# Row maxima of a causal attention as paired half-height products

### What does this kernel compute?

```python
scores = jnp.einsum('bhqd,bhkd->bhqk', Q, K) / jnp.sqrt(jnp.float32(d_k))
scores = jnp.where(causal, scores, -jnp.inf)
attn = jax.nn.softmax(scores, axis=-1)
out = jnp.einsum('bhqk,bhkd->bhqd', attn, V)
```

### What does the change do?

The first pass keeps three of the six part products (48 rows in place of 96). Its operands stand twice, in partitions 0 to 47 and, in new tiles, in 64 to 111, and two jobs are issued as a pair, one on each half of the rows. The first pass gets four banks, and the accumulator one: its four groups are copied out as each ends its first query block, by five copies a head in place of two. All pairs of a round stand after its fourth score tile, and they are spread over 0.92 of the rounds in place of 0.88. A head is loaded by 13 transfers in place of 7.

```diff
+    PAIRED = len(jobs) // 2
     R, T = len(rounds), 4 * len(rounds)
 
-
-    work = [sum(job[2] for job in jobs[:j + 1]) for j in range(len(jobs))]
-    job_end = [sum(w <= work[-1] * min(1.0, (g + 1) / R / 0.88) for w in work) for g in range(R)]
-    FS, NS, NE = 3, 3, 8
-
-    COPIES = (max(i for i, tiles in enumerate(rounds) if any(t[1] < 4 for t in tiles)), R - 1)
-    LOADED = 7 * DMA
+    work = [sum(job[2] for job in jobs[:2 * j + 2]) for j in range(PAIRED)]
+    pair_end = [sum(w <= work[-1] * min(1.0, (g + 1) / (2 * R) / 0.92) for w in work) for g in range(2 * R)]
+    FS, NS, NE = 4, 3, 8
+
+    FIRST_END = [4 * p + 3 for p in range(4)]
+    READS = 5
+    LOADED = 13 * DMA
...
+        q_upper = sb("q_upper", [P, 3, S], BF16)
+        k_upper = sb("k_upper", [P, 3, S], BF16)
...
-        acc_ps = ps("acc_ps", [P, 2, BANK])
+        acc_ps = ps("acc_ps", [P, BANK])
...
+                sp.dma_start(q[0:2 * HD], q_parts[n][0:2]).then_inc(full, DMA)
+                sp.dma_start(k[0:2 * HD], k_parts[n][0].partition_broadcast(2)).then_inc(full, DMA)
+                sp.dma_start(q[2 * HD:3 * HD], q_parts[n][0]).then_inc(full, DMA)
+                sp.dma_start(k[2 * HD:4 * HD], k_parts[n][1].partition_broadcast(2)).then_inc(full, DMA)
+                sp.dma_start(qu[64:64 + 2 * HD], q_parts[n][0:2]).then_inc(full, DMA)
+                sp.dma_start(ku[64:64 + 2 * HD], k_parts[n][0].partition_broadcast(2)).then_inc(full, DMA)
+                sp.dma_start(qu[64 + 2 * HD:64 + 3 * HD], q_parts[n][0]).then_inc(full, DMA)
+                sp.dma_start(ku[64 + 2 * HD:64 + 3 * HD], k_parts[n][1]).then_inc(full, DMA)
+                sp.dma_start(q[3 * HD:5 * HD], q_parts[n][1:3]).then_inc(full, DMA)
                 sp.dma_start(q[5 * HD:6 * HD], q_parts[n][0]).then_inc(full, DMA)
+                sp.dma_start(k[4 * HD:5 * HD], k_parts[n][0]).then_inc(full, DMA)
                 sp.dma_start(k[5 * HD:6 * HD], k_parts[n][2]).then_inc(full, DMA)
                 sp.dma_start(v_cols[:, h.slot], v_cols_dram[n]).then_inc(full, DMA)
...
-            def first_job(h, j):
-
-                qt, k0, width, diagonal, _ = jobs[j]
-                pe.wait_ge(first_read, h.past(J, max(0, j - FS + 1)))
-                done = pe.matmul(first_ps[:, j % FS, 0:width], q_rows[0:ROWS, h.slot, qt * P:(qt + 1) * P],
-                                 k_rows[0:ROWS, h.slot, k0:k0 + width], start=True, stop=diagonal is None)
-                if diagonal is not None:
-                    done = pe.matmul(first_ps[:, j % FS, diagonal:diagonal + P], ident_bf[:, :], mask_first[:, :],
-                                     start=False, stop=True)
-                done.then_inc(first_ready, 1)
+            def first_pair(h, i):
+
+                pe.wait_ge(first_read, h.past(J, max(0, 2 * i + 1 - FS + 1)))
+                for upper in range(2):
+                    j = 2 * i + upper
+                    qt, k0, width, diagonal, _ = jobs[j]
+                    q, k, row = ((q_rows, k_rows, 0), (q_upper, k_upper, 64))[upper]
+                    done = pe.matmul(first_ps[:, j % FS, 0:width], q[row:row + 3 * HD, h.slot, qt * P:(qt + 1) * P],
+                                     k[row:row + 3 * HD, h.slot, k0:k0 + width], start=True, stop=diagonal is None)
+                    if diagonal is None:
+                        done.then_inc(first_ready, 1)
+                for j in (2 * i, 2 * i + 1):
+                    diagonal = jobs[j][3]
+                    if diagonal is not None:
+                        pe.matmul(first_ps[:, j % FS, diagonal:diagonal + P], ident_bf[:, :], mask_first[:, :],
+                                  start=False, stop=True).then_inc(first_ready, 1)
...
             def times_v(h, g):
 
+                if g == 0:
+                    pe.wait_ge(acc_read, h.at(READS, 1))
+                elif g - 1 in FIRST_END:
+                    pe.wait_ge(acc_read, h.at(READS, 2 + FIRST_END.index(g - 1)))
                 for p, (kt, c, start, _) in enumerate(rounds[g]):
-                    if kt == 0 and c in (0, S // BANK - 1):
-                        pe.wait_ge(acc_read, h.at(2, 1 + c // 4))
                     pe.wait_ge(exp_ready, h.at(T, NS + 4 * g + p + 1))
-                    pe.matmul(acc_ps[32 * p:32 * p + VW, c // 4, start:BANK], v_cols[:, h.slot, kt, :],
+                    pe.matmul(acc_ps[32 * p:32 * p + VW, start:BANK], v_cols[:, h.slot, kt, :],
                               exps[:, (4 * g + p) % NE, start:BANK], start=kt == 0, stop=kt == 4 * c + 3,
                               tile_position=(0, 32 * p)).then_inc(pv_done, 1)
...
-            def job_if_due(h, j, due):
-
-                if due:
-                    first_job(h, j)
-                return j + due
+            def pairs_due(h, i, due):
+
+                for n in range(i, due):
+                    first_pair(h, n)
+                return max(i, due)
 
             def step(h, last):
 
-                n, j = h.next(1), len(jobs) + 1 if last else 0
+                n, i = h.next(1), PAIRED + 1 if last else 0
                 if not last:
                     pe.wait_ge(loaded[n.slot], n.filled(LOADED))
                 for g in range(R):
-                    if j == len(jobs):
+                    if i == PAIRED:
                         turn_maxima(n)
-                        j += 1
+                        i += 1
                     if g + 1 == R and not last:
                         pe.wait_ge(shift_stored, n.past(2 * DMA, 2 * DMA))
                     m, t0 = (h, 4 * g + 4) if g + 1 < R else (n, 0)
-                    for i in range(4):
-                        j = job_if_due(n, j, j < job_end[g])
-                        if i == 2:
+                    for t in range(4):
+                        if t == 2:
                             times_v(h, g)
-                            j = job_if_due(n, j, j < job_end[g])
                         if g + 1 < R or not last:
-                            scores(m, t0 + i)
-                    while j < job_end[g]:
-                        j = job_if_due(n, j, True)
+                            scores(m, t0 + t)
+                    if i < PAIRED:
+                        i = pairs_due(n, i, pair_end[2 * g + 1])
...
-            def exponentials(h, g):
+            def exponentials(h, g, copies=nothing):
                 for t, (_, _, start, _) in enumerate(rounds[g], 4 * g):
                     act.wait_ge(second_ready, h.at(T, t + 1))
                     act.wait_ge(pv_done, h.at(T, t + 1))
                     nc.scalar.activation(exps[:, t % NE, start:BANK], second_ps[:, t % NS, start:BANK],
                                          ACT.Exp, scale=HD ** -0.5).then_inc(exp_ready, 1)
+                    if t % 4 == 2:
+                        copies()
 
             def step(h, last):
                 for g in range(R):
                     if g + 1 < R:
-                        exponentials(h, g + 1)
+                        exponentials(h, g + 1, lambda: copy_out(h, g))
                     elif not last:
-                        exponentials(h.next(1), 0)
-                    if g in COPIES:
+                        exponentials(h.next(1), 0, lambda: copy_out(h, g))
+                    else:
                         copy_out(h, g)
 
             def copy_out(h, g):
-                s = COPIES.index(g)
-                act.wait_ge(out_stored[s], h.past(4 * DMA, 0))
-                act.wait_ge(pv_done, h.at(T, NE + 4 * g + 4))
-                nc.scalar.copy(out_t[:, s, :], acc_ps[:, s, :]).then_inc(acc_read, 1)
+                if g in FIRST_END:
+                    p = FIRST_END.index(g)
+                    act.wait_ge(out_stored[0], h.past(4 * DMA, 0))
+                    act.wait_ge(pv_done, h.at(T, NE + 4 * g + p + 1))
+                    nc.scalar.copy(out_t[32 * p:32 * p + VW, 0, :], acc_ps[32 * p:32 * p + VW, :]).then_inc(acc_read, 1)
+                elif g == R - 1:
+                    act.wait_ge(out_stored[1], h.past(4 * DMA, 0))
+                    act.wait_ge(pv_done, h.at(T, NE + 4 * g + 4))
+                    nc.scalar.copy(out_t[:, 1, :], acc_ps[:, :]).then_inc(acc_read, 1)
...
                 for j, (qt, _, width, _, piece) in enumerate(jobs):
-                    dve.wait_ge(first_ready, h.at(J, j + 1))
+                    if j % 2 == 0:
+                        dve.wait_ge(first_ready, h.at(J, j + 2))
                     nc.vector.reduce_max(piece_max[:, qt, piece:piece + 1], first_ps[:, j % FS, 0:width],
                                          AX.X).then_inc(first_read, 1)
```

More of the change, by code:

```diff
@@ L181, in load @@
                 q, k, n, full = q_rows[:, h.slot, :], k_rows[:, h.slot, :], h.index, loaded[h.slot]
[L182 to L185, removed]
+                qu, ku = q_upper[:, h.slot, :], k_upper[:, h.slot, :]
+                sp.dma_start(q[0:2 * HD], q_parts[n][0:2]).then_inc(full, DMA)
[7 more added lines that the diff above has]
```

(22 more changed lines are left out.)

### What does the profiler show before the change?

The page is one execution under the profiler, slowest core; times in us unless marked ns, Lnnn a source line. Parts: engine busy times, 40 slices in busy tenths (PEclk is TensorE's granted clock), DMA queues, the critical chain, the costliest instruction groups (busy, mean ns, idle before and its releaser), DMA issues. The chain is left out here.

```text
span 6529.1 us, 101602 instructions
## 1 busy us (share of the span) xinstructions
PE 5865.2 (90%) x29700; PEld 2741.1 (42%) x29700; DVE 4215.3 (65%) x6934; ACT 2697.6 (41%) x5424; POOL 1252.0 (19%) x681
## 2 busy tenths in 40 slices
PE   7699999999997886999999999979897989678889
PEld 3223333333333552233333333336554555466655
DVE  5688787877862236887878878622345632798832
ACT  1046666666673221566666666732221111000011
POOL 1598700000000112000000000001131100577710
PEclk9789999999998997899999999989998999777799
DMA  6412200000002123000000000021101110000011
GB/s 182 123 57 79 67 19 30 17 30 21 27 4 89 55 83 122 23 23 29 18 30 17 30 24 24 4 82 50 48 10 54 39 47 29 27 20 19 20 37 32
DMA packets 216345, 283.99 MB, mean 43 GB/s; under 512 B 17186, under 2 KB 188196, under 8 KB 207140
## 3 DMA queue, kind: packets, MB, share of 16 engines
q1 hardware_dynamic: 198180, 246.14, 12.1%
q0 software_dynamic: 4064, 25.18, 1.1%
q10 hardware_dynamic: 13600, 6.56, 0.3%
HBM read 183.19 MB, written 94.11 MB: 42 GB/s over the span
## 5 line engine op out<-in xcount | busy, mean ns | idle before, releaser
L351 DVE TENSOR_REDUCE a_piece_max<-a_first_ps 128x1 f32<-128x512 f32 (+3 forms) x4608 | 2676.2, 640 | 643.5 <-PE a_first_ps L244 397.5
L323 ACT ACTIVATE a_exps<-a_second_ps 128x512 f32<-128x512 f32 (+3 forms) x4608 | 2243.0, 566 | 1306.1 <-PE a_second_ps L257 809.1
L241 PE MATMUL a_first_ps<-a_k_rows,a_q_rows 96*128 96x512 bf16 (+3 forms) x4608 | 1730.7, 379 | 129.9 <-DMA a_v_cols<-v_cols 98.3
L257 PE MATMUL a_second_ps<-a_q_rows,a_k_rows 98*128 98x512 bf16 (+3 forms) x4608 | 1557.6, 365 | 41.1 <-ACT a_exps L323 27.5
L270 PE MATMUL a_acc_ps<-a_exps,a_v_cols 128*32 128x512 f32 (+3 forms) x9216 | 1213.6, 572 | 0.0
L241 PEld LDWEIGHTS a_first_ps<-a_k_rows,a_q_rows 96*128 96x128 bf16 x4608 | 449.7, 98 | 1410.7 <-DVE a_piece_max L351 1060.4
L257 PEld LDWEIGHTS a_second_ps<-a_q_rows,a_k_rows 98*128 98x128 bf16 x4608 | 444.5, 98 | 589.0 <-ACT a_exps L323 332.0
L888 POOL MEMSET m_spread<- 16x256 f32 x2 | 0.6, 302 | 3038.0 <-POOLq L1960 3038.0
L1034 PE MATMUL f_up_ps<-f_xt,f_wi 128*128 128x512 f32 x896 | 406.7, 597 | 9.8 <-DMA f_bias_out<-in_L_ffn_down_bias_dram 9.8
L1045 PE MATMUL f_y_ps<-f_wd,f_act_t 128*128 128x256 f32 x1792 | 392.1, 379 | 0.0
L1045 PEld LDWEIGHTS f_y_ps<-f_wd,f_act_t 128*128 128x128 f32 x1792 | 338.3, 190 | 46.5 <-issue 1.9
(11 more groups left out here) (216 smaller groups left out, 5322.0 us busy)
## 6 DMA issues: line engine op xcount, KB each, us to landing
v_cols<-p_v_tiles SPq DMA_DIRECT2D x16, 1024.0 KB, 7.1
a_v_cols<-v_cols SPq DMA_DIRECT2D x32, 512.0 KB
f_raw<-x SPq DMA_DIRECT2D x32, 512.0 KB, 4.5
q_parts<-p_parts SPq DMA_DIRECT2D x32, 384.0 KB, 2.7
k_parts<-p_parts SPq DMA_DIRECT2D x32, 384.0 KB, 2.8
a_q_rows<-q_parts SPq DMA_DIRECT2D x32, 384.0 KB
a_k_rows<-k_parts SPq DMA_DIRECT2D x32, 384.0 KB
x<-f_y SPq DMA_DIRECT2D x24, 512.0 KB, 3.2
```

What stands on the lines that cost most here:

```text
L241: done = pe.matmul(first_ps[:, j % FS, 0:width], q_rows[0:ROWS, h.slot, qt * P:(qt + 1) * P], k_rows[0:ROWS, h.slot, k0:k0 + width], start ...
L257: done = pe.matmul(second_ps[:, slot, start:BANK], k_rows[0:ROWS + 2, h.slot, kt * P:(kt + 1) * P], q_rows[0:ROWS + 2, h.slot, q0 + start: ...
L323: nc.scalar.activation(exps[:, t % NE, start:BANK], second_ps[:, t % NS, start:BANK], ACT.Exp, scale=HD ** -0.5).then_inc(exp_ready, 1)
L351: nc.vector.reduce_max(piece_max[:, qt, piece:piece + 1], first_ps[:, j % FS, 0:width], AX.X).then_inc(first_read, 1)
```

### What were the times without the change?

| What | Before |
|---|---|
| measured time, median of 3 | 6534.62 us |
| span of the profiled execution | 6529.1 us |
| TensorE busy (products) | 5865.2 us, 90% |
| VectorE busy | 4215.3 us, 65% |
| ScalarE busy | 2697.6 us, 41% |
| row maxima on VectorE (L351) | 4608 x 640 ns |
| first-pass products (L241) | 4608, 1730.7 us busy |
| exponentials (L323) | 4608 x 566 ns |

### Did it help?

Change in run time: +4.3%.

The changed kernel takes 6816.12 us (median of 4 runs, 6805.63 to 6821.67) against 6534.49 us: 1.0429 times the time before, 95% interval 1.0414 to 1.0444. It is 282 us slower, where 235 us less was forecast. The time lies in the two attention blocks: from first to last product each takes some 130 us more, and its first product stands some 13 us later behind what comes before the block.

A forecast was written before the change was run, and what follows sets the result against it. With TensorE down to 88 us a head, VectorE's 84.9 us bind; with a 6 us gap and some 5 us for waits and copies, about 96 us. Some 30 heads x 8 = 240 us less: 6300 us, range 6180 to 6470.

The forecast's parts named there:

- Rows share the array as columns do: Maxima products on TensorE: two run beside each other on separate rows, as the V product's eight instructions share columns in 1.06 us.
- 0.25 us less was forecast for a round: Loop from V product to score tile: without the maxima product between them, a round falls from 2.75 to about 2.5 us.
- That takes 16 us a head off TensorE: TensorE in a head: pairing saves about 72 x 0.22 = 16 us, so that 88 us remain.
- VectorE's 84.9 us then bind, with a gap of 6 us: VectorE in a head: its 84.9 us of work set the pace, plus the gap between two heads, estimated at 6 us.
- Some 5 us for bunched waits and copies: Per head: some 5 us added for third pairs waiting for VectorE to free two banks and three extra accumulator copies.
- The gap shrinks, because maxima are spread to 0.92: VectorE between two heads: the 10.39 us gap falls to an estimated 6 us, with maxima over 0.92 instead of 0.88 of rounds.
- More loads are hidden: Pass that opens each attention block: it stays with VectorE, and more loads are hidden; no size of its own given.

### Why was the prediction wrong?

The forecast said that half-height products beside each other take 16 us a head off TensorE and leave it 88, that VectorE then sets the pace, that a head falls from 104 to about 96 us, and that the kernel so gains 235 us. It lost 282. The steps from the kernel before, each one measured by a kernel of its own (the first difference to 6535.73 us of the same chip):

| Step | Time after it, us | Step, us |
|---|---|---|
| four banks, one accumulator, five copies | 6565.85 | +30 |
| all jobs of a round past its fourth score tile | 6758.74 | +193 |
| spread to 0.92, waits by pairs, 13 transfers | 6854.87 | +96 |
| half height, one after the other | 7195.58 | +341 |
| the halves beside each other: the change | 6816.12 | -379 |

**The main cause** is the two together: the arrangement costs 322 us with no pairing in it, 193 of them for the place past the fourth score tile alone, and the pairing that was to pay for it wins only 39, because half height costs nearly what the overlap saves, 341 against 379 us.

**"Rows share the array as columns do": right.** The two products of a pair start 0.01 us apart, and with both on the same rows, so that they can't overlap, the kernel takes 7195.58 us, 379 more. The Trainium skill, "TensorE: Matmul & The Clock Gate", Part 3, says that products in separate row groups run concurrently with starts some 4 ns apart. The trace agrees, with a median of 3 ns. The 23 rounds of a head that have no third pair, no copy and no part in the head's end fell from 2.96 to 2.79 us, where 0.25 us less was forecast for a round.

**"That takes 16 us a head off TensorE": the step that failed.** From 3000 to 4000 us its products kept TensorE busy 104.0 us a head, the time at the lower clock included (921.74 us over 8.86 heads), where 88 were forecast and 102.4 measured before (985.78 over 9.63). The sum took the 0.22 us between two products as the price of a product of any height, and let each pair save a whole one. A pair saves only the narrower of its two: over the 72 pairs of a head 30976 columns, or 60.5 products of 512, some 13 us (an estimate at 0.22 us each), and 12.6 were won (379 us over 30 heads). And a product of 48 rows next to one of 96 to 128 starts 0.31 us after it, either way round, while its weight load starts with it instead of ahead of it. With 100 such crossings a head, at 0.09 us, that is 9 us; half height in place of full, with the products one after the other, cost 341 us, 11.4 a head. The kernel before with nothing altered but 48 rows in place of 96 takes 7617.68 and 7689.59 us; its heads at the full clock take 124.8 us in place of 102.6. Pairs with fewer crossings were not run.

**"VectorE's 84.9 us then bind, with a gap of 6 us": not reached.** With some 1 us a head won by pairing, TensorE's work did not fall below VectorE's. TensorE's products do stand 3.8 us a head for VectorE's maxima, which they did not before, but 3.6 with full-height products in the same places: this wait came with the places and not with the pairs. The sum also put VectorE's idle time within a head at nothing. Its maxima keep it busy 83 us of a head as before (84), while its idle time within a head rose from 10.8 to 17.9 us and between heads from 9.5 to 11.9.

**"Some 5 us for bunched waits and copies": mis-sized.** TensorE takes its work in order, so a pair that waits for banks holds up the score tiles behind it. The third pair of a round waited 1.03 us and ScalarE then stood 1.85. Moving the jobs past the fourth score tile, and four banks with five copies, cost 193 + 30 us with full-height products, 7.4 us a head over 30 heads, before the waits by pairs.

**"The gap shrinks, because maxima are spread to 0.92": true of the spread alone, and it saved nothing.** The kernel before with its spread made 0.92 has a gap of 7.5 us on average in place of 9.5, but takes 6579.53 us, 46 more: the turn and the store of the maxima come close before the score tiles that need them, and the end of a head takes 15.5 us in place of 12.9. In the changed kernel the gap grew to 11.9 us, as the place alone makes it 12.8, and TensorE stood 1.89 and 2.21 us for the turn and the store. Undoing the spread in the changed kernel with its pairs in two places gained nothing (6790.05 against 6760.79 us): more rounds then have a third pair.

**"More loads are hidden": not for the first head of a block.** Its first product waited 65.1 us for its last load where it had waited 55.9, and started at 297.1 in place of 284.4 us; the kernels with 7 transfers start it at 284 to 286. In the second block it waited 53.3 us in place of 42.4.

**Left out of the forecast: the clock.** It stood at its lower level, 1.2 of 2.4 GHz, 11.4 us a head in place of 1.5, behind waits of TensorE of 1 to 2 us. What this costs by itself was not isolated. Products of 512 start 0.40 us apart there in place of 0.22, so the 9.9 us more can account for at most some 4.5 of the 8.5 us that a head grew (an estimate). The place needs no clock to cost: in heads where it never fell, the kernel with four banks and five copies takes 103.5 us, and 109.4 with its jobs moved past the fourth score tile. How the 96 us of the third step divide among spread, waits by pairs and loads was not run; 13 of them lie ahead of the first product.

### What carries over to other kernels?

Before halving products by row tiling, count how often the order of work changes from one height to another, and price each change from a trace: here 100 changes of 0.09 us ate 9 of the 13 us that pairing could save. Where two engines are nearly level, small interleaved steps through few buffers feed the second one; putting all of them in one place turns the queue of the first into a wait for everyone behind it. And time an arrangement once with the old operation in it: 6854.87 us would have shown the loss with no pairing at all.

### What did the runs show of the hardware?

A change between a full-height (96 to 128 rows) and a half-height (48 rows) product costs 0.09 us: starts 0.31 us apart in place of 0.22, in both directions, in each kernel that has both, and 0.22 throughout in the one with the same order at full height. Half-height products on the same rows follow each other at 0.22 us. Ahead of a product with V the change costs nothing more: it starts 0.31 us behind a product of 96 rows and 0.32 behind one of 48.

The granted clock fell behind short waits: the 1.03 us wait of a third pair was followed by a granted clock of 0.50 and V products of 1.78 us in place of 1.06. And a kernel that alternated heights held the lower level with TensorE busy: 0.50 from 3250 to 3300 us with TensorE busy 50.00 of 50 us, and one of its heads took 210 us in place of 124.8.
